# Issuing an attention's DMA transposes from ScalarE's queue instead of SyncE's

### What is the reference?

```python
xn = layernorm(x)                          # x: (2, 8192, 1024)
# attention block, 16 heads of 64
a = rmsnorm(xn);  q, k, v = split(a @ w_qkv)
s = q . k[t - offset] / 8 + pos_bias       # 44 offsets, masked where t < offset
o = softmax(s) . v[t - offset]
y = xn + o * sigmoid(a @ w_gate + b_gate) @ w_out
y = y + silu(rms(y) @ w_ffn_gate) * (rms(y) @ w_ffn_up) @ w_ffn_down
# feed-forward network, hidden 4096
h = silu(xn @ w1) * (xn @ w2)              # each with a scale by row
h = gelu(gelu(h @ h1) @ h2)
return x + y + h @ w3
```

### What does the change do?

The three transposing DMA starts of a unit move from SyncE's program to ScalarE's. The first two units' queries and keys are issued ahead of ScalarE's first eviction of the network; from then on ScalarE, having taken a unit's exponentials, issues that unit's probabilities and the queries and keys of the unit after next. The other loads stay on SyncE.

```diff
@@ scalar_prog
+        def transposes(u):
+            qt, g = u // 4, u % 4
+            i = u & 1
+            r = HALO + qt * 128
+            if u >= 2:
+                a.wait_ge(t_qk, u - 1)
+            a.dma_start(qT3[i], d_q.ap()[qt * 128:(qt + 1) * 128, g * 256:(g + 1) * 256],
+                        transpose=True).then_inc(q_tr[i], 16)
+            a.dma_start(kT3[i], d_kv.ap()[r - 128:r + 128, g * 512:g * 512 + 256], transpose=True).then_inc(q_tr[i], 16)
+
+        a.wait_ge(q_st[0], store_count(len(tiles) - 2))
+        a.wait_ge(q_st[1], store_count(len(tiles) - 1))
+        transposes(0)
+        transposes(1)
...
@@ scalar_prog, end of unit(u)
+            a.wait_ge(a_ex, 4 * (u + 1))
+            if u >= 2:
+                a.wait_ge(t_av, u - 1)
+            a.dma_start(PT3[i], s_P[i][:, :], transpose=True).then_inc(q_pt[i], 16)
+            if u + 2 < NU:
+                transposes(u + 2)
@@ sync_prog, loads(u)
             s.dma_start(s_qu[i][:, :], d_q.ap()[qt * 128:(qt + 1) * 128, g * 256:(g + 1) * 256]).then_inc(q_qu[i], 16)
-            s.dma_start(qT3[i], d_q.ap()[qt * 128:(qt + 1) * 128, g * 256:(g + 1) * 256],
-                        transpose=True).then_inc(q_tr[i], 16)
-            s.dma_start(kT3[i], d_kv.ap()[r - 128:r + 128, g * 512:g * 512 + 256], transpose=True).then_inc(q_tr[i], 16)
@@ sync_prog, the loop over the products
                 s.wait_ge(a_ex, 4 * (u + 1))
-                if u >= 2:
-                    s.wait_ge(t_av, u - 1)
-                s.dma_start(PT3[i], s_P[i][:, :], transpose=True).then_inc(q_pt[i], 16)
                 if u + 2 < NU:
                     loads(u + 2)
```

### What does the profiler show before the change?

The page is one execution under the profiler, slowest core; times in us unless marked ns, Lnnn a source line. Parts: engine busy times, 40 slices in busy tenths (PEclk is TensorE's granted clock), DMA queues, the critical chain, the costliest instruction groups (busy, mean ns, idle before and its releaser), DMA issues.

```text
span 3541.4 us, 40546 instructions; the slowest of 8 cores (3501.2 to 3541.4 us)
## 1 busy us (share of the span) xinstructions
PE 3356.3 (95%) x15952; PEld 1512.8 (43%) x15952; DVE 1276.4 (36%) x1517; ACT 744.4 (21%) x1201; POOL 113.8 (3%) x219
## 2 busy tenths in 40 slices
PE   2789999998989999999999999899999989999999
PEld 1334444444434444444444444344444434444444
DVE  3334111466656566663111566663000003211122
ACT  2334311222222223231011223221000001111100
POOL 0000000000000000000000000000000000000000
PEclk8899999999999999999999999999999999999999
DMA  9532354599999999999634698995445467543466
GB/s 196 144 131 84 116 111 79 113 153 170 171 143 166 167 175 177 169 177 200 141 72 80 130 184 173 161 171 114 75 80 95 83 102 185 156 82 72 80 137 182
DMA packets 349610, 477.89 MB, mean 135 GB/s; under 512 B 153312, under 2 KB 294768, under 8 KB 322032
## 3 DMA queue, kind: packets, MB, share of 16 engines
q0 software_dynamic: 30960, 223.88, 37.1%
q1 hardware_dynamic: 318464, 251.41, 31.1%
HBM read 608.88 MB, written 59.79 MB: 189 GB/s over the span
## 4 chain that ended last, share of the span: by engine, by line
PE 82%; DMA 8%; DVE 4%; issue 3%; SPq 2%; ACT 1%; DVEq 0%; ACTq 0%
PE p_f L472 73%; PE p_gm L381 6%; DMA s_PT<-s_P 3%; PE p_o L427 2%; DMA d_kv<-s_kv 1%; DMA s_x<-x_in 1%; DVE s_xa L526 1%; DMA s_ones<-ones_in 1%; DVE s_ssp L573 1%; DVE s_prod L570 1%; DMA s_kT<-d_kv 1%; SPq L964 1%; DMA s_xx<-x_in 1%; PE p_S L399 0%; DVE s_tab L587 0%
## 5 line engine op out<-in xcount | busy, mean ns | idle before, releaser
L472 PE MATMUL p_f<-s_R,s_slab 128*128 128x512 bf16 x11264 | 2462.2, 380 | 4.5 <-DVE s_oo L670 3.3
L472 PEld LDWEIGHTS p_f<-s_R,s_slab 128*128 128x128 bf16 x11264 | 1097.2, 98 | 1335.7 <-issue 37.4
L381 PE MATMUL p_gm<-s_wm,s_xa 128*128 128x512 bf16 x1408 | 315.0, 386 | 59.6 <-ACT s_kv L732 59.2
L472 PE MATMUL p_f<-s_xn,s_slab 128*128 128x512 bf16 x1408 | 306.8, 381 | 5.4 <-ACT s_hatt L806 5.4
L784 ACT ACTIVATE s_R<-p_f,s_cst 128x1024 bf16<-128x1024 f32 x128 | 142.8, 1115 | 774.2 <-PE p_f L472 773.5
L670 DVE SCALAR_TENSOR_TENSOR s_oo<-p_f,s_cst,s_xx 128x1024 f32<-128x1024 f32 x16 | 20.5, 1284 | 648.9 <-DMA s_xx<-x_in 499.2
L381 PEld LDWEIGHTS p_gm<-s_wm,s_xa 128*128 128x128 bf16 x1408 | 139.2, 99 | 234.7 <-issue 75.7
L662 DVE SCALAR_TENSOR_TENSOR s_R<-p_f,s_cst,s_R 128x1024 bf16<-128x1024 f32 x64 | 82.1, 1284 | 361.8 <-PE p_f L472 361.8
L472 PEld LDWEIGHTS p_f<-s_xn,s_slab 128*128 128x128 bf16 x1408 | 138.3, 98 | 173.8 <-issue 9.4
L606 DVE TENSOR_REDUCE s_acc<-s_prod 128x256 f32<-128x1792 f32 x64 | 207.0, 3234 | 0.0
L767 ACT ACT_TABLE_LOAD x64 | 82.1, 1283 | 589.4 <-DVE s_ss L598 589.4
(11 more groups left out here) (71 smaller groups left out, 1128.7 us busy)
## 6 DMA issues: line engine op xcount, KB each, us to landing
s_slab<-h_in POOLq DMA_DIRECT2D x128, 1024.0 KB, 9.9
s_slab<-w_in POOLq DMA_DIRECT2D x48, 1024.0 KB, 9.0
s_ksp<-d_kv SPq DMA_DIRECT2D x192, 256.0 KB, 9.5
s_tab<-d_grep SPq DMA_DIRECT2D x64, 512.0 KB, 6.8
s_slab<-wf_in POOLq DMA_DIRECT2D x22, 1024.0 KB, 8.8
s_x<-x_in SPq DMA_DIRECT2D x7, 2048.0 KB, 13.8
d_kv<-s_kv SPq DMA_DIRECT2D x28, 512.0 KB, 2.8
s_wm<-wm_in POOLq DMA_DIRECT2D x8, 1024.0 KB, 44.1
```

Of the source, the lines that this page charges most:

```text
L381: mm = t.matmul(p_gm[gi & 3][:, :], xa3[p][:, kc, tt * 128:(tt + 1) * 128], wm3[2 * w + half][:, kc, :], start=(kc == 0), stop=(kc == 7))
L472: mm = t.matmul(p_f[G & 1][:, b * 512:(b + 1) * 512], w[:, w0 + kc * 128:w0 + (kc + 1) * 128], src[:, kc, c0 + b * 512:c0 + (b + 1) * 512] ...
```

### How long did it take before?

| what | value |
|---|---|
| time, median of 3 runs | 3572.72 us (3571.52 to 4002.38) |
| profiled execution, its own time | 3543.01 us |
| its span, slowest core | 3541.4 us (cores 3501.2 to 3541.4) |
| PE (TensorE) busy | 3356.3 us, 95% |
| DVE (VectorE) busy | 1276.4 us, 36% |
| ACT (ScalarE) busy | 744.4 us, 21% |
| chain that ended last | PE 82%, DMA 8%, DVE 4%, issue 3% |
| of it, the transfer from `s_P` to `s_PT` | 3% |
| `s_PT` from issue to landing, min / median / max | 3.1 / 4.3 / 30.9 us |
| `s_qT`, `s_kT`, median from issue to landing | 10.3, 8.8 us |

### Did it help?

Run time went up by 11.5%.

The changed kernel took 3977.95 us (median of 4 runs, 3965.13 to 4009.34) against 3572.12 us for the kernel before, run beside it: a ratio of 1.115, 95% interval 1.103 to 1.127. The loss is some 400 us. In the profiled execution the slowest core's span grew by 444.5 us, from 3541.4 to 3985.9. In some executions, of every kernel here, the cores of one die (0 to 3 or 4 to 7) run at a lower granted clock and take longer; in the experiments such cores are left out.

What follows compares the result with a forecast made beforehand. TensorE was taken to set the pace, with loads and ScalarE's work mostly hidden beneath its products. 3572.7 us, less 65 for late landings, plus 5 for ScalarE's issuing, gave about 3513 us, range 3460 to 3590.

Steps and rivals of the forecast that it cites:

- They no longer stand behind the unit's bulk loads: Transposes of the probabilities, out of SyncE's queue into their own: late landings mostly go, returning about 60 to 70 us.
- 93 us together: TensorE's stalls at the value product: 44.7 us waiting for probabilities plus 48.2 us at weight loads, some 15 us each.
- I allow 5 us: ScalarE's price for issuing transposes, 7.65 us per slow unit mostly hidden, and for the first two units' transposes: 5 us.
- The rival in the prediction: Long landings follow transposes into ScalarE's queue, hold ScalarE, delay evictions: some 3650 us; slower by over 2% given 0.12.

### Why was the prediction wrong?

**The main cause.** A separate queue did not free the transposes, it made them share. In the kernel before, the probabilities and the unit's loads are served one after the other from one queue. In the changed kernel they are in flight together, beside the weight slabs from GpSimd's queue; in such microseconds the engines moved 106 GB/s, and these grew from 82 to 710 us of the attention's first stage. The probabilities landed late (median 10.2 us instead of 4.3, and over 13 us 30 times of 64 instead of 7) and TensorE waited 403.3 us for them instead of 44.7. They were not issued later: second units of a pair had 13.7 us from issue to need before, and 15.4 us after. That cause was shown from both sides: with the loads held back until the probabilities had landed, ScalarE still issuing, the kernel came back to 3641.62 us; with the weight loads cut to an eighth the change cost 27.5 us, and the wait was 3.1 us. The Trainium skill's page "DMA: Bandwidth & Descriptors" says, under "Issuing engines are not separate DMA queues", that DMAs issued by different engines run on the same 16 DMA engines and interleave, and that issuing from several saves only the sequencer's time. This trace agrees, and shows a loss of 11.5% where the page names none. The Trainium skill's page "DMA: Bandwidth & Descriptors", section "Queues, rings and completion order", has each DMA engine take turns between queues packet by packet. That fits the mean time of a load's packet, 0.121 us instead of 0.056; the turns themselves no run here shows.

**"They no longer stand behind the unit's bulk loads", so 60 to 70 us come back: the step that failed.** The prediction took the late landings for waits behind loads in SyncE's queue, and gave the new queue no price on the DMA engines. The place in the queue was not what cost time. Of the two longest landings before the change, 26.56 and 30.87 us, the last 17.4 and 21.2 us came after all loads ahead had landed, with a weight slab from GpSimd's queue in flight; the engines moved 82 GB/s during the first landing, against 168 in the stage. With the probabilities put behind 896 KB of loads in the old queue, the ratio was 1.001. The kernel before already issued them ahead of the loads of the unit after next; the change took that away.

**"93 us together" was counted twice.** The prediction added the matmuls' wait of 44.7 us at the value product and its weight loads' 48.2. They are the same stalls seen on two rows: after the change they read 415.4 and 403.3 us, 25 times each, and cannot both fit into 444.5 us of growth. What there was to gain was about 45 us.

**"I allow 5 us" for ScalarE**, which now issues the transposes, was small, but not the mistake. ScalarE stood 668.4 us in issues, and all idle time of TensorE ahead of the large product grew by only 43.0 us, 18.5 of that at one wait for VectorE. With queries and keys alone moved, and waits that keep the two queues' transposes apart, ScalarE's evictions cost 63.2 us: a case where they do reach TensorE.

**The rival in the prediction** had half of it: long landings that come from the engines and follow the transposes into ScalarE's queue. It put the price on ScalarE's evictions, at 3650 us, and not on the landings themselves, for which TensorE waited 25 times instead of 6.

**What stays open.** Why the rate falls so far when transposes, copies and slabs are in flight at once. Copies are not needed for it: with the loads held until the probabilities had landed, transposes beside a slab alone moved 100 GB/s in some 200 us. But meeting a slab is not always slow: with the probabilities behind the loads in the old queue it was 188 GB/s, in 86 us. Why holding the loads longer, until the queries and keys had landed too, was worse (3848.1 us) is shown in part: in it, copies moved 779 KB in the first 3 us of a late landing of the probabilities, and 264 KB in that of the others. The 70-odd us between the kernel with held loads and the kernel before are TensorE's wait for the probabilities, 119.6 us instead of 44.7.

### What carries over to other kernels?

Where the DMA engines are already full in a stage (share 0.98 here), a second issuing queue added no room: 168 GB/s became 129. A small transfer with a deadline was safer here in one queue with the bulk loads, ahead of them or behind, than beside them in a queue of its own. Before giving it one, look in the timeline at what other queues issue in the same microsecond. When two rows of one engine's waits name the same line, take one of them.

### What did the runs show that I had not expected?

- Putting a transfer with a deadline behind 896 KB of loads in one queue raised its median landing to 11.3 us and cost nothing (ratio 1.001); with nearly the same median landing, 10.2 us, in a queue of its own, the kernel lost 11.5%. The tail decides: landings of over 13 us were 4 of 64 there and 30 in the queue of its own (same core), and TensorE's waits 54.2 and 403.3 us in total.
- A DMA issue can hold its engine over 20 us: 22.76 us on ScalarE and 26.00 on SyncE, at the same time.
- TensorE's clock adds to a stall: after 20.14 us of waiting, 64 matmuls took 15.57 us at a granted clock of 0.89, and the next 64 took 13.92 at 1.00.
- The longest landings before the change were for the most part not waits behind loads: in one of them, for 10 us, only a transpose and a weight slab were moving, at 18 to 61 GB/s.
